# Two reference layers on eight cores: stage two with features on partitions, scan and norm work moved between engines

### What does this kernel compute?

```python
# stage one:  xn = layernorm(x);  x = x + mamba(xn) + attention_stack(xn)
# mamba, 512 channels, 16 states:
a_bar = exp(dt[..., None] * a_diag);  bx = dt_mean * B[:, :, None, :] * xa[..., None]
h = a_t * h + bx_t;  y = einsum('bdn,bn->bd', h, c_t)        # a scan over 256 tokens
out = (y * silu(z)) @ out_w + out_b
# attention_stack, twice: 8 heads of 64, local window of 128
q, k, v = split(shift(x) @ wqkv);  q = l2norm(q) * qs;  k = l2norm(k) * ks;  q, k = rotary(q, k)
x = x + softmax(8 * q @ k.T + mask) @ v @ wo
x = x + (a * gelu(g)) @ w2 + b2                              # a, g = split(layernorm(shift(x)) @ w1 + b1)

# stage two:  xn = layernorm(x);  x = x + linear_attention(xn) + routed_ffn(xn)
# linear_attention, 16 heads of 64
q, k, v = silu(x @ Wq), silu(x @ Wk), silu(x @ Wv);  q, k = l2norm(q), l2norm(k)
o_t = (q_t @ state) * sigmoid(x @ Wf - dt_bias)
state = A * state + beta_t * outer(k_t, v_t)
o = o * rsqrt(mean(o * o) + 1e-5) * norm_w * sigmoid(x @ Wg + bg);  out = o @ Wo
# routed_ffn: gelu(x @ W1.T) @ W2.T plus a top-8 mixture over 128 rank-one latents
```

### Which lines change?

- Stage two: forget and output gates are computed with features on partitions, over all 512 tokens at once, and their biases are added by ScalarE with the sigmoid; the extra bias products on TensorE are gone. In the output product the values (or the state) are now the stationary operand and the scores (or the queries) the moving one, with two heads in the two column halves one after the other; o comes out transposed, so its transposes are gone. The sums of squares of q and of o are products with a block matrix of ones, 512 columns wide. Products are ordered by kind: all keys, all values, all gates, then hidden columns, then scores and outputs tile by tile.
- Powers on GpSimd become a logarithm and an exponential on ScalarE, with table loads placed by hand.
- Stage one: the inputs of the mamba layer (weights, convolution) come before the first attention tile. Scan rows are cut in halves of two chunks, placed at 32 points from the second tile of layer 0 on. Input, product and sum of a half are one instruction over 128x1024. The decays lie in two PSUM banks, the rows of B are broadcast by DMA, and four PSUM banks instead of five serve the attention stack.
- The softmax is normalized after the product with the values (one 128x512 multiplication for a tile, with the reciprocals transposed on TensorE) instead of on the probabilities. q is scaled by ScalarE, k by GpSimd, and the rotary tables are formed on GpSimd.

```diff
-FFN_BANKS = 5
+FFN_BANKS = 4
...
-FFN_ROWS = (3, 2)
-PLACES = [(0, NT - 1, 0), (0, NT - 1, 1)] + [("ffn", 0, i) for i in range(FFN_ROWS[0])] + ["layer"] \
-    + [(1, t, i) for t in range(NT) for i in range(2)] + [("ffn", 1, i) for i in range(FFN_ROWS[1])]
-ROW_AT = {place: n for n, place in enumerate(PLACES)}
-assert len(PLACES) == NS
+EARLY = 1
+POINTS = [(0, 1, p) for p in "CD"] + [(0, t, p) for t in (2, 3) for p in "BCD"] \
+    + [("ffn", 0, p) for p in ("norm", 1, 3, 5, "down", "next")] + [("layer", 0), ("layer", 1)] \
+    + [(1, t, p) for t in range(NT) for p in "BCD"] + [("ffn", 1, p) for p in ("norm", 1, 3, 5)]
+HALF_AT = {point: j for j, point in enumerate(POINTS)}
...
-    decay = sb("decay", [P, 4, L])
-    zT = decay[:, 0:HC, :]
-    st = sb("st", [P, 4, L])
+    st = sb("st", [P, 2 * SLOTS, L])
+    zT = st[:, 0:HC, :]
+    decay = ps[:, DECAY_BANK:DECAY_BANK + 2, :]
...
-    ORDER = ("x", "ident", "qkv0", "rope", "window", "ssm_in", "conv", "wo0", "ssm_rates", "ffn0", "qkv1", "wo1", "ffn1",
+    ORDER = ("x", "ident", "ssm_in", "conv", "qkv0", "rope", "window", "ssm_rates", "wo0", "ffn0", "qkv1", "wo1", "ffn1",
...
-            for h in range(NH):
-                rows = slice(h % 2 * DH, (h % 2 + 1) * DH)
+            for pair in range(PAIRS):
                 for k in range(0 if t else 1, 2):
-                    last = mm(bank[rows, h // 2 * P:(h // 2 + 1) * P],
-                              vv[:, (g + k - 1) % 3, h * DH:(h + 1) * DH], pT[:, h, k, :],
-                              k == 0 or t == 0, k == 1)
+                    for half in range(2):
+                        h, rows = 2 * pair + half, slice(half * DH, (half + 1) * DH)
+                        last = mm(bank[rows, pair * P:(pair + 1) * P],
+                                  vv[:, (g + k - 1) % 3, h * DH:(h + 1) * DH], pT[:, h, k, :],
+                                  k == 0 or t == 0, k == 1)
...
+        def scale_queries(l, t):
+            g = l * NT + t
+            FB.emptied(act, ("q", l, t))
+            act.wait_ge(rnorm_ready, g + 1)
+            for h in range(NH):
+                rows = qk[:, 0, h * DH:(h + 1) * DH]
+                last = run(rows, rows, ACT.Copy, scale=rnorm[:, 0, h:h + 1])
+            last.then_inc(q_ready, 1)
...
-                if i >= 4:
-                    act.wait_ge(scanned, i - 3)
-                run(decay[:, i % 4, :], dt[:, c, :], ACT.Exp, scale=-(n + 1.0)).then_inc(decay_ready, 1)
+                    MB.emptied(act, ("mean",))
+                if i >= 2:
+                    act.wait_ge(scanned, i - 1)
+                run(decay[:, i % 2, :], dt[:, c, :], ACT.Exp, scale=-(n + 1.0)).then_inc(decay_ready, 1)
...
-            for half in halves:
-                first = ROW_AT[place] * IC + 2 * half
-                pair = (first, first + 1)
-                for i in pair:
-                    dve.wait_ge(decay_ready, i + 1)
-                    dve.wait_ge(bx_ready, i + 1)
-                    s = st[:, i % 4, :]
-                    nc.vector.tensor_tensor_scan(s, decay[:, i % 4, :], s, 0.0, ALU.mult, ALU.add)\
-                        .then_inc(scanned, 1)
-                for i in pair:
-                    n, c = STEPS[i]
-                    crow = MB.filled(dve, ("Crow", n))
-                    dve.wait_ge(scanned, i + 1)
-                    dst = y[:, c, :] if n == 0 else st[:, i % 4, :]
-                    ins = tt(dst, st[:, i % 4, :], crow, ALU.mult)
-                    ins.then_inc(MB.emptied_sem["dve"] if c == IC - 1 else hc_ready, 1)
+            n, half = divmod(j, 2)
+            slot = 2 * (j % SLOTS)
+            dve.wait_ge(bx_ready, j + 1)
+            for c in (2 * half, 2 * half + 1):
+                i = n * IC + c
+                dve.wait_ge(decay_ready, i + 1)
+                s = st[:, slot + c % 2, :]
+                nc.vector.tensor_tensor_scan(s, decay[:, i % 2, :], s, 0.0, ALU.mult, ALU.add).then_inc(scanned, 1)
+            crow = CB.filled(dve, ("Crow", n)).unsqueeze(1).to_broadcast([P, 2, L])
+            dve.wait_ge(scanned, n * IC + 2 * half + 2)
+            dst = st[:, slot:slot + 2, :] if n else y[:, 2 * half:2 * half + 2, :]
+            ins = tt(dst, st[:, slot:slot + 2, :], crow, ALU.mult)
+            ins.then_inc(CB.emptied_sem["dve"] if half else hc_ready, 1)
...
+            FB.emptied(dve, ("s", l, t, PAIRS - 1))
+            nc.vector.reciprocal(rsum[:], rsum[:]).then_inc(rinv_ready, 1)
+            if (l, t) == (0, 0):
                 clip_rates()
-            for p in range(PAIRS):
-                FB.emptied(dve, ("s", l, t, p))
-                chain(nc.vector.reciprocal(rsum[:, p, :], rsum[:, p, :]))
-                s = sm[:, p, :, lo:2 * P]
-                tt(s, s, spread(rsum[:, p, :], [P, 2, 2 * P - lo]), ALU.mult).then_inc(p_ready, 1)
...
-            if t + 1 < NT:
-                normalize(l, t + 1)
...
+        def normalize_out(l, t):
+            src = split3(FB.filled(dve, ("oT", l, t)), FC)
+            FB.emptied(dve, ("rb", l, t))
+            tt(oT[:], src, oT[:], ALU.mult).then_inc(FB.emptied_sem["dve"], 1)
...
+        def scale_keys(l, t):
+            g = l * NT + t
+            FB.emptied(pool, ("k", l, t))
+            pool.wait_ge(rnorm_ready, g + 1)
+            rows = qk[:, 1, :].rearrange("p (h d) -> p h d", h=NH)
+            nc.gpsimd.tensor_tensor(rows, rows, spread(rnorm[:, 1, :], [P, NH, DH]), ALU.mult).then_inc(k_ready, 1)
...
+            n, half = divmod(j, 2)
+            slot = 2 * (j % SLOTS)
+            pool.wait_ge(b_loaded[n % 2], 16 * (n // 2 + 1))
+            if j - SLOTS >= 2:
+                pool.wait_ge(y_added, j - SLOTS - 1)
+            row = brow[:, n % 2, :].unsqueeze(1).to_broadcast([P, 2, L])
+            nc.gpsimd.tensor_tensor(st[:, slot:slot + 2, :], row, xa[:, 2 * half:2 * half + 2, :], ALU.mult)\
+                .then_inc(bx_ready, 1)
...
+        def outputs(t):
+            pe.wait_ge(v_ready, t + 1)
+            BK.emptied(pe, ("s", t, LH // QUAD - 1))
+            if t:
+                pe.wait_ge(qd_ready, t)
+                BK.emptied(pe, ("u", t - 1, 1))
+            for i in range(2):
+                bank = BK.claim(pe, ("o", t, i))
+                pairs = [(j, half, slice(half * LD, (half + 1) * LD), slice((j % 4) * P, (j % 4 + 1) * P))
+                         for j in range(4 * i, 4 * i + 4) for half in range(2)]
+                if t:
+                    for j, half, part, at in pairs:
+                        mm(bank[part, at], state[part, t - 1, j, :], qd[part, j, :], j == 4 * i, False)
+                for j, half, part, at in pairs:
+                    h = 2 * j + half
+                    last = mm(bank[part, at], v[:, t, h * LD:(h + 1) * LD], sm[:, h, :], t == 0,
+                              t == 0 or j == 4 * i + 3)
+                close(last)
+        def output_sums(t):
+            for i in range(2):
+                bank = BK.claim(pe, ("ss", t, i))
+                pe.wait_ge(osq_ready, 2 * t + i + 1)
+                close(mm(bank, const("blocks"), osq[:, 4 * i:4 * i + 4, :], True, True))
+        def result_hidden(t):
             at = slice(t * P, (t + 1) * P)
...
-                    part = slice(h % 2 * LD, (h % 2 + 1) * LD)
-                    last = mm(bank[:, i * P:(i + 1) * P], kT[part, h // 2, :], qT[part, h // 2, at],
-                              True, True)
-                close(last)
             if t + 1 < NT:
-                keys_values(t + 1)
-            if t:
-                finish(t - 1)
-            pe.wait_ge(v_ready, t + 1)
-            BK.emptied(pe, ("s", t, LH // QUAD - 1))
-            if t:
-                pe.wait_ge(qd_ready, t)
-                BK.emptied(pe, ("u", t - 1, 1))
-            for i in range(2):
-                bank = BK.claim(pe, ("o", t, i))
-                part = slice(i * LD, (i + 1) * LD)
-                for j in range(LH // 2):
-                    out, h = bank[:, j * LD:(j + 1) * LD], 2 * j + i
-                    if t:
-                        mm(out, qd[part, j, :], state[part, j, :], True, False)
-                    last = mm(out, sm[:, h, :], v[:, t % 2, h * LD:(h + 1) * LD], t == 0, True)
...
+        def output_roots(t):
+            for i in range(2):
+                BK.emptied(act, ("o", t, i))
+                run(osq[:, 4 * i:4 * i + 4, :], og[:, 4 * i:4 * i + 4, :], ACT.Square).then_inc(osq_ready, 1)
+            for i in range(2):
+                bank = BK.filled(act, ("ss", t, i))
+                run(bank, bank, ACT.Ln, scale=1.0 / LD, bias=tiny[:]).then_inc(oln_ready, 1)
+            for i in range(2):
+                bank = BK.bank(("ss", t, i))
+                act.wait_ge(oln_ready, 2 * t + i + 1)
+                run(bank, bank, ACT.Exp, scale=-0.5).then_inc(oroot_ready, 1)
```

More of the change, by code:

```diff
@@ L430, in loads_done, with load_row, rows_free @@
             eng.wait_ge(loaded[group], 16 * len(loads[group]))
+    def load_row(sp, n):
+        if n >= 2:
```

(153 more changed lines are left out.)

969 lines of the change are left out of this document (482 added, 487 removed).

### Where does the old version spend its time?

How to read it: one execution, slowest core, us unless ns; L and a number is a source line. 1 busy time by engine, 2 the same in 40 slices (tenths; PEclk the granted TensorE clock), 3 DMA queues, 4 the chain that set the end, 5 groups by cost and what they waited for, 6 DMA issues and landing times.

```text
span 660.9 us, 6290 instructions; the slowest of 8 cores (657.6 to 660.9 us)
## 1 busy us (share of the span) xinstructions
PE 520.3 (79%) x2146; PEld 324.3 (49%) x2146; DVE 416.0 (63%) x588; ACT 234.1 (35%) x481; POOL 337.5 (51%) x226
## 2 busy tenths in 40 slices
PE   3797898565779656656735577979999999999897
PEld 2345364343235333433523333738556587686675
DVE  5648555957887999999997779463014522702722
ACT  1245765424322524525252345036262302302101
POOL 1311202326886897988875588142642822813611
PEclk9897979677878687787757888979899987977959
DMA  8792000011001100000040600010000000000000
GB/s 194 186 276 49 3 8 1 9 59 37 0 1 49 38 1 8 1 8 1 1 167 6 194 0 0 2 63 1 0 1 0 1 9 0 1 8 1 8 1 8
DMA packets 24846, 23.17 MB, mean 35 GB/s; under 512 B 12030, under 2 KB 21854, under 8 KB 24814
## 3 DMA queue, kind: packets, MB, share of 16 engines
q1 hardware_dynamic: 24814, 22.77, 12.3%
HBM read 21.18 MB, written 0.52 MB: 33 GB/s over the span
## 4 chain that ended last, share of the span: by engine, by line
PE 40%; DVE 19%; issue 18%; POOL 15%; ACT 4%; DMA 3%; SPq 1%; DVEq 0%; POOLq 0%; ACTq 0%
PE ps L1530 25%; PE ps L481 13%; POOL one_st L1246 6%; POOL one_y L1264 5%; DVE one_st L1019 4%; DVE one_qk L946 3%; DMA one_sm<-in_L_ffn_k_scale 2%; DVE one_sm L946 2%; POOL two_on L1901 1%; DVE one_scratch L946 1%; DVE one_st L946 1%; DVE one_nmax L1063 1%; POOL two_o L1901 1%; POOL one_rnorm L1236 1%; PE ps L1538 1%
## 5 line engine op out<-in xcount | busy, mean ns | idle before, releaser
L1019 DVE TENSOR_TENSOR_SCAN one_st<-one_decay,one_st 128x512 f32<-128x512 f32 x64 | 120.3, 1919 | 7.1 <-POOL one_st L1246 7.0
L1246 POOL TENSOR_TENSOR one_st<-one_brow,one_xa 128x512 f32<-128x512 f32 x64 | 104.7, 1662 | 12.9 <-ACT one_brow L732 12.9
L1264 POOL TENSOR_TENSOR one_y<-one_y,one_st 128x512 f32<-128x512 f32 x60 | 90.6, 1532 | 35.0 <-DVE one_st L946 35.0
L732 ACT ACTIVATE one_decay<-one_dt 128x512 f32<-128x512 f32 x64 | 39.4, 632 | 79.9 <-DVE one_st L1019 79.9
L481 PE MATMUL ps<-one_wqkv,one_hT 128*128 128x512 f32 x96 | 55.2, 727 | 14.2 <-ACT one_sm L732 12.0
L481 PE MATMUL ps<-one_hT,one_w 128*128 128x512 f32 (+3 forms) x128 | 54.6, 590 | 6.2 <-ACT one_scratch L732 4.1
L1233 POOL TENSOR_SCALAR one_ssq<-one_ssq 128x8 f32<-128x8 f32 x16 | 9.8, 615 | 83.3 <-DVE one_ssq L1046 83.3
L601 PE MATMUL ps<-one_ident,one_sm 128*128 128x128 f32 x112 | 20.8, 326 | 31.6 <-DVE one_scratch L946 16.6
L481 PEld LDWEIGHTS ps<-one_hT,one_w 128*128 128x128 f32 (+1 forms) x128 | 26.2, 232 | 34.8 <-issue 22.5
L481 PEld LDWEIGHTS ps<-one_wqkv,one_hT 128*128 128x128 f32 x96 | 21.7, 235 | 43.6 <-issue 24.2
L1693 ACT ACT_TABLE_LOAD x14 | 18.0, 1283 | 62.2 <-PE ps L1530 62.0
(11 more groups left out here) (223 smaller groups left out, 1082.5 us busy)
## 6 DMA issues: line engine op xcount, KB each, us to landing
one_wqkv<-in_L_ffn_wqkv SPq DMA_DIRECT2D x2, 1536.0 KB, 8.8
one_w<-in_L_ffn_w SPq DMA_DIRECT2D x2, 1364.0 KB
one_w<-in_L_ffn_w SPq DMA_DIRECT2D x2, 640.0 KB
one_xs<-in_L_attn_x SPq DMA_DIRECT2D x2, 512.0 KB, 5.3
one_in_w<-in_L_attn_in_w SPq DMA_DIRECT2D x1, 1024.0 KB, 14.4
one_wo<-in_L_ffn_wo SPq DMA_DIRECT2D x2, 512.0 KB, 7.0
two_wq<-in_L_attn_Wq SPq DMA_DIRECT2D x1, 1024.0 KB, 5.5
two_w1t<-in_W_turned SPq DMA_DIRECT2D x1, 1024.0 KB, 6.0
```

Of the source, the lines that this page charges most:

```text
L732: return nc.scalar.activation(out, src, func, **kw)
L1019: nc.vector.tensor_tensor_scan(s, decay[:, i % 4, :], s, 0.0, ALU.mult, ALU.add)\
L1246: nc.gpsimd.tensor_tensor(st[:, i % 4, :], brow[:, n % 2, :], xa[:, c, :], ALU.mult)\
L1264: nc.gpsimd.tensor_tensor(y[:, c, :], y[:, c, :], st[:, i % 4, :], ALU.add).then_inc(y_added, 1)
```

### How fast was the old version?

| what | before |
|---|---|
| median time | 662.13 us |
| span of the profiled execution | 660.9 us |
| TensorE busy (share of the span) | 520.3 us (79%) |
| VectorE busy | 416.0 us (63%) |
| ScalarE busy | 234.1 us (35%) |
| GpSimd busy | 337.5 us (51%) |
| scan inputs on GpSimd, 64 of 128x512 | 104.7 us |
| scan sums on GpSimd, 60 of 128x512 | 90.6 us |
| scans on VectorE, 64 of 128x512 | 120.3 us |

### Did it help?

The kernel now needs 20.2% less time.

The kernel takes 532.6 us, the median of four runs (527.26 to 541.0), against 662.19 us before. The ratio is 0.7977 (95% interval 0.7948 to 0.8006), or 134 us less.

A forecast was written before the change was run, and what follows sets the result against it. VectorE was taken to bound stage one and TensorE stage two. From 662 us, 34 us saved in stage two and 28 us in stage one gave 600 us, between 562 and 635.

The forecast's parts named there:

- both limits: Whole kernel: stage one held by VectorE (busy 39.61 of 40 us), stage two by TensorE (39.90 of 40 us).
- 28 in stage one: Stage one: 28 us saved, counted from 31 us less on VectorE, as GpSimd could bind next.
- 34 in stage two: Stage two: about 34 us saved, from cheaper output products and dropped bias products, with 10 us allowed for waits.
- the scan and its products stay: Stage one: the scan and its products remain as they were; no saving was counted for them.
- two slots: Stage one: two PSUM decay slots make ScalarE and VectorE wait, 1 us at each of 64 scans; slower kernel, chance 0.05.
- the multiplication of the probabilities: Stage one: VectorE loses this 26.6 us; an output multiplication comes back, eight of some 0.7 us.
- the norms of q and k: Stage one: VectorE loses the multiplication of q and k by their norms, 10.5 us between 120 and 420 us.
- the idea of the sum: Stage one: work taken off VectorE, 31 us net, shortens the stage because VectorE binds; 28 us counted.
- feared that it would bind next: Stage one: GpSimd keeps about the same elements and, taken for 32.54 of 40 us, can become the limit.
- priced at 0.10 us a record: Stage two: turned output products cost 0.10 us each, 23.2 us for 224 records, saving 37.8 us.
- The 10 us for waits between the engines in each tile: Stage two: each tile's output waits for a chain over VectorE, ScalarE, TensorE and back; 10 us allowed, an estimate.
- The block sums for the narrow sums and transposes: Stage two: block sums of q and o replace narrow sums and transposes of o; taken as even.

### Why was the prediction right in kind and wrong in size?

The prediction was 600 us, between 562 and 635; the kernel takes 532.6. The direction and both limits were right: stage one was held by VectorE, stage two by TensorE. Both stages gave more than was counted, 80 us for 28 in stage one and 55 us for 34 in stage two, by the profiled executions.

**The step that failed: "the scan and its products stay".** The prediction counted only the instructions that leave VectorE and took the 64 scans at the price that they had. The products with C kept theirs (37.6 us before, 36.6 us after, without the first row); the scans did not: their busy time fell from 120.3 to 74.5 us, because their decays moved from SBUF to PSUM. With two inputs in SBUF a scan and a GpSimd instruction take turns: the same scan of 128x512 took 1.19 us at its shortest before and 2.20 us at the median, and 1.19 to 1.22 us throughout after. That is the main cause of the outcome: with the decays alone moved back to SBUF the kernel took 570.05 us, 41 us more, and single scans took up to 3.35 us; no other part that was undone alone cost as much. The prediction saw the new place of the decays, but only as a risk: two slots, over which ScalarE and VectorE might wait for each other for 64 us. Instead VectorE was idle ahead of its scans for only 5.8 us, while a GpSimd input was formed.

The Trainium skill bears on this: "SBUF — State Buffer", section "Who interferes with whom", says that a VectorE instruction with two SBUF inputs contends with a GpSimd instruction that reads SBUF, and that with at most one it does not. The traces of this case agree, with 2.20 and 1.20 us for one and the same scan.

**The probabilities and the norms were counted in part.** Taking the multiplication of the probabilities off VectorE was counted with 26.6 us less some 6 us that come back, and the norms of q and k with 10.5 us. These are the instructions between 120 and 420 us; over the whole kernel they took 33.9 and 16.7 us, and 5.5 us came back. With the scans' 45.8 us that makes 91 of the 94 us that VectorE lost. The multiplications of the probabilities, too, have both inputs in SBUF. With them alone put back into the changed kernel it took 563.38 us, 35 us more; they were busy for 45.2 us there, beside GpSimd instructions of 1024 columns, where undisturbed ones of that shape (0.69 and 0.42 us) would take 20.

**The two together are most of stage one.** With both put back, the kernel took 600.19 us and stage one ended 72 us later, of the 80 us that it had gained. VectorE's busy time and the beginning of stage two, by profile, move together:

| kernel | VectorE busy, us | stage two begins, us |
|---|---|---|
| changed | 322.1 | 345.1 |
| decays in SBUF | 357.6 | 387.7 |
| probabilities scaled | 359.1 | 383.3 |
| both | 389.0 | 417.4 |
| before | 416.0 | 425.3 |

The rows are those of each run's slowest core. So the idea of the sum, that what VectorE loses the stage gains, was sound: VectorE lost 94 us over the kernel and not 31, 85 of them in stage one, which got 80 us shorter. The 7.9 us between the last two lines were not taken apart. What lies between these two kernels there is the norms of q and k (16.7 us of VectorE before), the rotary tables, GpSimd's powers, the inputs of the mamba layer ahead, and the places of the rows (12 us when they alone were put back).

**What did not matter.** GpSimd's wider instructions: cut in two again, they changed the time by nothing beyond the interval of 5 us (528.23 us). The prediction kept GpSimd's work as it was and feared that it would bind next; its inputs and sums went from 195.3 to 146.7 us, since GpSimd no longer stood behind VectorE.

**Stage two.** The output products were priced at 0.10 us a record, as the attention product of stage one cost on average. That average was taken over two clocks: the attention product cost 0.062 us a record where the granted clock was 1.00 (32 records in 1.99 us) and 0.117 us where it was 0.50 (32 in 3.74 us). After the change the clock was 1.00 throughout the tiles of stage two, and the output products took 15.0 us where 23.2 were expected. The order of the column halves counts too, but for less than the clock: with four products in one half, then four in the other, a record took 0.096 us at the clock 1.00, and stage two 6.5 us more.

The prediction also had no term for the clock on the side of what goes. The 61.0 us of the old output products are a sum of two groups that overlap; by the time that passed they were 53.7 us, now 14.3, so 39 us were saved. In each of the last three tiles the old ones ran at 0.18 us a record for 3 to 5 us, then the granted clock fell from 1.00 to 0.50 and a record took 0.31 us. At 0.18 throughout they would have taken some 38 us; so about 15 of the 39 us, an estimate from these numbers, is the clock that no longer falls, and about 24 us the products themselves. Of these 24, some 6.5 are the alternating halves. The rest was not taken apart: the operands are turned, and state and score products no longer stand in turn. In the first tile, where there is no state, the old score products took 0.11 us a record (3.5 us for 32) at the clock 1.00, so standing in turn with state products may have cost more than the operands' places.

The 10 us for waits between the engines in each tile did not come: TensorE was idle for 9.0 us of stage two after and for 11.2 us before. The block sums for the narrow sums and transposes came out nearly even, as supposed: 14.8 us came, 8.8 and 4.6 us went. Last, products that the change leaves as they were also got cheaper, as with the 48 records of the state's update, 8.9 to 5.8 us, which directly followed the old output products; the granted clock of stage two was 0.99 against 0.87. Why the clock stayed up was not tested.

### What carries over to other kernels?

Before pricing an instruction by its mean, look at its shortest and its median: where they lie far apart, something stands in its way, and on an engine that binds, a change that removes that something is worth the difference on every such instruction. Before taking a price per record from TensorE's groups, split them by the granted clock: one mean here held 0.062 and 0.117 us. When VectorE and GpSimd work side by side, put one of the two inputs of VectorE's frequent instructions in PSUM, or move the instruction to data that already lies there, as with the softmax's norm taken after the product. For products with 64 columns of weights, let the column half change often in program order.

### What did the runs show of the hardware that was not expected?

- The price of contention grows with the neighbour: behind GpSimd instructions of 512 columns (1.26 us) a scan took at most 2.29 us, behind those of 1024 columns (2.35 us) up to 3.35 us. Busy time in the profile includes this standing still, so a busy share near 100% need not be work.
- At a granted clock of 1.00, a product with 64 columns of weights and 128 moving costs 0.067 us a record when the next one goes to the other column half (15.0 us for 224), and 0.096 us when four in a row go to the same half (21.5 us for 224); one with 128 columns of weights costs 0.12 us (5.8 us for 48). Changing the half after every second product was as cheap, 0.062 us (1.99 us for 32, attention product before). On this the Trainium skill, "TensorEngine Tiling (Array Packing)", section "Key Properties", says that different tiles can load weights and multiply in parallel; the traces agree as far as the order lets them.
- Products of 64 rows and of 128 rows with 64 columns moving, two records of each in turn, cost 0.18 us a record at the clock 1.00; those of 128 rows among themselves 0.11 us (3.5 us for 32).
- The granted clock of stage two was 0.99, nearly all of it at 2.4 GHz, over a stretch in which TensorE was busy for 171.51 of 180.50 us; before it was 0.87, at 224.84 busy of 236.00 us. TensorE's busy share was 95% in both. Before, the clock fell to 1.2 GHz 3 to 5 us after the start of each of the three runs in which state and score products stood in turn, and came back 14 to 17 us later; the runs do not tell the cause.
